# One block of column tiles per chunk in a fused recurrent-attention and expert kernel

### What does this kernel compute?

```python
# attention, chunk by chunk, for each batch and head
o_inter = einsum('bhid,bhde->bhie', qb * exp(lb)[..., None], S)          # the state's share
A = einsum('bhid,bhjd->bhij', qb, kb) * exp(where(mask, lb_i - lb_j, -inf))
o_intra = einsum('bhij,bhjd->bhid', A, vb)                                # the values
kd = kb * exp(tot - lb)
S = exp(tot) * S + einsum('bhjd,bhje->bhde', kd, vb)                      # the state's new products
...
o = o * rsqrt(mean(o * o, -1) + 1e-6) * norm_weight                       # sums of squares
s = o @ Wo.T
# experts: x_in = x[bidx, top-k idx]
h = silu(x_in @ w_gate.T) * (x_in @ w_up.T)
out = zeros.at[bidx, idx].add(gating * (h @ w_down.T))
x = x + s * silu(out)
```

### What was edited?

The values of all 16 heads of a chunk become one block, on every fourth step. The state's share, the sums of squares (of the chunk before) and the state's new products are written as column tiles too and stand directly around it, ahead of the scores. Heads are placed in pairs of neighbours, so that the masks and the weights' order change with them; a fifth decay buffer and a second buffer for `kd` are made out of other tiles.

```diff
     MASKED = -1e30
+    DECS = 5
...
-    AFTER_GATE = {0: ("kt", 0, 0), 1: ("v", 0, 1), 2: ("u", 0, 0), 3: ("x", 0, 0), 4: ("kt", 0, 1),
-                  6: ("x", 0, 1), 7: ("u", 0, 1), 8: ("kt", 0, 2), 9: ("k", 1, 0), 10: ("k", 1, 1),
-                  11: ("q", 1, 0), 12: ("q", 1, 1), 13: ("u", 0, 2), 14: ("x", 0, 2), 15: ("x", 0, 3)}
-    AFTER_DOWN = {1: ("y", -1, 3), 5: ("y", 0, 0), 9: ("y", 0, 1), 13: ("y", 0, 2), 14: ("v", 1, 0)}
+    AFTER_GATE = {0: ("kt", 0, 0), 1: ("v", 0, 1), 2: ("kt", 0, 1), 3: ("x", 0, 0), 6: ("x", 0, 1), 7: ("kt", 0, 2),
+                  9: ("k", 1, 0), 10: ("k", 1, 1), 11: ("q", 1, 0), 12: ("q", 1, 1), 13: ("v", 1, 0),
+                  14: ("x", 0, 2), 15: ("x", 0, 3)}
+    AFTER_VALUES = {4: ("u", 0, 0), 8: ("u", 0, 1), 12: ("u", 0, 2)}
+    AFTER_DOWN = {1: ("y", -1, 3), 5: ("y", 0, 0), 9: ("y", 0, 1), 14: ("y", 0, 2)}
...
-                        act.activation(s_sb[ch % 2], m_ps[:, 0:D], ACT.Copy)
-                        act.activation(ms[:, ch:ch + 1], m_ps[:, D:D + 1], ACT.Copy).then_inc(m_read, 1)
+                        act.activation(s_sb[ch % 2], m_ps[:, 0:D], ACT.Copy).then_inc(m_read, 1)
...
-                    if t >= 4:
-                        act.wait_ge(av_done, t // 2 - 1)
+                    if t == 4:
+                        act.wait_ge(topk, TOP_STEPS + 2)
+                    if t >= DECS:
+                        act.wait_ge(av_done, (t - DECS) // NG + 1)
...
                     elif kind == "u":
                         for kk in range(KD):
-                            mm = pe.matmul(m_ps[:, kk * P:(kk + 1) * P], kd[:, kk * P:(kk + 1) * P],
-                                           v_pad[:, m, kk * G4:(kk + 1) * G4, 0:3:2, :], start=True, stop=True)
+                            for j in range(G4):
+                                rows = slice(PAIR * j, PAIR * (j + 1))
+                                mm = pe.matmul(m_ps[rows, kk * P:(kk + 1) * P], kds[m % 2][:, kk, rows],
+                                               v_pad[:, m, kk * G4:(kk + 1) * G4, 0:3:2, :], start=(kk == 0),
+                                               stop=True, skip_group_check=True)
...
-                        pe.wait_ge(sq_added, b * TPB + m + 1)
-                        mm = pe.matmul(m_ps[:, D:D + 1], sq[:, 0, :], one_col[:, :], start=True, stop=True)
...
+                def squares(ch):
+                    pe.wait_ge(sq_added, ch + 1)
+                    for j in range(G4):
+                        mm = pe.matmul(o_ps[PAIR * j:PAIR * (j + 1), D + ch:D + ch + 1], sq[:, 0, PAIR * j:PAIR * (j + 1)],
+                                       one_col[:, :], start=True, stop=True, skip_group_check=True)
+                    mm.then_inc(sq_summed, 1)
...
+                def values(ch):
                     b, c = ch // TPB, ch % TPB
+                    pe.wait_ge(m_read, order["v", b, c // 2] + 1)
+                    if ch >= 1:
+                        pe.wait_ge(o_lo, ch)
+                        squares(ch - 1)
+                    if c >= 1:
+                        pe.wait_ge(m_read, order["u", b, c - 1] + 1)
+                        pe.wait_ge(qs_done, b + 1)
+                        for k in range(KD):
+                            for j in range(G4):
+                                mm = pe.matmul(o_ps[PAIR * j:PAIR * (j + 1), k * P:(k + 1) * P],
+                                               state[:, k, PAIR * j:PAIR * (j + 1)],
                                                qs[b % 2][:, k, c * P:(c + 1) * P], start=(k == 0), stop=False,
                                                skip_group_check=True)
+                        mm.then_inc(inter_done, 1)
+                    pe.wait_ge(a_read, NG * (ch + 1))
+                    for kk in range(KD):
+                        for late in range(2):
+                            for j in range(G4):
+                                h = (kk * G4 + j) * 2 + late
...
-                    if u % 2 == 0 and 2 <= u <= TS:
-                        values(u // 2 - 1)
+                    if u % NG == 0 and NG <= u <= TS:
+                        values(u // NG - 1)
+                    if job_of("values", u):
+                        make(job_of("values", u))
+                    if u == TS + 1:
+                        pe.wait_ge(o_lo, NT)
+                        squares(NT - 1)
```

More of the change, by code:

```diff
@@ L223, in _ @@
                 pool.affine_select(out=block_mask[:, :, :, :], in_=block_mask[:, :, :, :], compare_op=ALU.is_ge,
-                                   fill=0.0, base=0, pattern=[[-HD, G4], [-HD * G4, 2], [0, HD]],
+                                   fill=0.0, base=0, pattern=[[-PAIR, G4], [-HD, 2], [0, HD]],
                                    channel_multiplier=1).then_inc(setup, 1)
@@ L227, in _ @@
                 pool.affine_select(out=block_mask[:, :, :, :], in_=block_mask[:, :, :, :], compare_op=ALU.is_ge,
-                                   fill=0.0, base=HD - 1, pattern=[[HD, G4], [HD * G4, 2], [0, HD]],
+                                   fill=0.0, base=HD - 1, pattern=[[PAIR, G4], [HD, 2], [0, HD]],
                                    channel_multiplier=-1).then_inc(setup, 1)
@@ L486, in mixed @@
     FIRST = [("k", 0, 0), ("k", 0, 1), ("q", 0, 0), ("q", 0, 1), ("v", 0, 0), ("v", 0, 1)]
-    AFTER_GATE = {0: ("kt", 0, 0), 1: ("v", 0, 1), 2: ("u", 0, 0), 3: ("x", 0, 0), 4: ("kt", 0, 1),
-                  6: ("x", 0, 1), 7: ("u", 0, 1), 8: ("kt", 0, 2), 9: ("k", 1, 0), 10: ("k", 1, 1),
-                  11: ("q", 1, 0), 12: ("q", 1, 1), 13: ("u", 0, 2), 14: ("x", 0, 2), 15: ("x", 0, 3)}
-    AFTER_DOWN = {1: ("y", -1, 3), 5: ("y", 0, 0), 9: ("y", 0, 1), 13: ("y", 0, 2), 14: ("v", 1, 0)}
+    AFTER_GATE = {0: ("kt", 0, 0), 1: ("v", 0, 1), 2: ("kt", 0, 1), 3: ("x", 0, 0), 6: ("x", 0, 1), 7: ("kt", 0, 2),
[3 more added lines that the diff above has]
+    AFTER_DOWN = {1: ("y", -1, 3), 5: ("y", 0, 0), 9: ("y", 0, 1), 14: ("y", 0, 2)}
+    PLACES = {"gate": AFTER_GATE, "values": AFTER_VALUES, "down": AFTER_DOWN}
     SPECIAL = {("gate", 1): None, ("gate", 3): None, ("down", 0): ("top", 0, 0), ("gate", 5): ("x", 0, 0)}
@@ L495, in job_of @@
             return SPECIAL[place, u]
-        table = AFTER_GATE if place == "gate" else AFTER_DOWN
-        if u % SB not in table:
+        if u % SB not in PLACES[place]:
             return None
-        kind, later, m = table[u % SB]
+        kind, later, m = PLACES[place][u % SB]
         b = u // SB + later
@@ L504, in mixed @@
     for u in range(LAST):
-        for where in ("gate", "down"):
+        for where in PLACES:
             if job_of(where, u):
@@ L527, in mixed @@
         lb_row = [sb(f"lb_row{s}", [P, HH, P]) for s in range(2)]
-        top_idx = sb("top_idx", [2 * B * E, CAP])
-        top_rev = sb("top_rev", [2 * B * E, CAP])
         k_f = sb("k_f", [P, KD, N])
@@ L532, in mixed @@
         kd = sb("kd", [P, D])
-        dec_both = sb("dec_both", [P, 2, G4, P])
-        dec = [dec_both[:, s, :, :] for s in range(2)] + [dec_more[:, s, :].rearrange("p (h n) -> p h n", h=G4) for s in range(2)]
+        kds = [kd[:, :].rearrange("p (k n) -> p k n", k=KD), k_f[:, :, (TPB - 1) * P:]]
+        dec_both, dec_last = sb("dec_both", [P, 2, G4, P]), sb("dec_last", [P, G4, P])
+        top_idx, top_rev = dec_last[:, 0, :], dec_last[:, 1, :]
+        batch_base = dec_last[:, 2, 0:B * E].rearrange("p (b e) -> p b e", b=B)
+        dec = [dec_both[:, s, :, :] for s in range(2)] + [dec_more[:, s, :].rearrange("p (h n) -> p h n", h=G4) for s in range(2)] \
+            + [dec_last[:, :, :]]
         state, sq = (small[:, n * D:(n + 1) * D].rearrange("p (k n) -> p k n", k=KD) for n in range(2))
@@ L551, in mixed @@
         idx_all = sb("idx_all", [P, E, B], I32)
-        batch_base = sb("batch_base", [P, B, E])
         f_at = [f32(w_r[:, b, :, :]).rearrange("p l n -> p (l n)")[:, 0:TPB * D] for b in range(B)]
@@ L613, in mixed @@
         s_step, o_sq, o_hi, o_lo = sem("s_step"), sem("o_sq"), sem("o_hi"), sem("o_lo")
-        s_out, sq_added = pair("s_out"), sem("sq_added")
+        s_out, sq_added, sq_summed = pair("s_out"), sem("sq_added"), sem("sq_summed")
         zero_set, zeroed, base_set = sem("zero_set"), sem("zeroed"), sem("base_set")
@@ L770, in _ @@
                         load_stacks((b + 1) * TPB)
-                    if u % NG == 2 and u >= 6 and (u - 6) // NG < NT:
-                        store_s((u - 6) // NG)
+                    if u % NG == 3 and u >= 7 and (u - 7) // NG < NT:
+                        store_s((u - 7) // NG)
                     if u == TS:
@@ L781, in _ @@
                             fetch_x(n)
-                        sp.wait_ge(av_done, TS // 2)
+                        sp.wait_ge(av_done, NT)
                         for n in range(6, B):
@@ L968, in decays @@
                 def decays(t):
-                    ch, g, p = t // NG, t % NG, t % 4
+                    ch, g, p = t // NG, t % NG, t % DECS
```

(44 more changed lines are left out.)

### What does the profiler show before the change?

How to read it: one execution, slowest core, us unless ns; L and a number is a source line. 1 busy time by engine, 2 the same in 40 slices (tenths; PEclk the granted TensorE clock), 3 DMA queues, 4 the chain that set the end, 5 groups by cost and what they waited for, 6 DMA issues and landing times.

```text
span 888.0 us, 15837 instructions
## 1 busy us (share of the span) xinstructions
PE 803.0 (90%) x5648; PEld 684.7 (77%) x5648; DVE 564.9 (64%) x1026; ACT 502.0 (57%) x1168; POOL 432.1 (49%) x393
## 2 busy tenths in 40 slices
PE   2764689999999999999999999999999999999950
PEld 1553578888888888888888888888888888888850
DVE  6586356656865676557655775567556866556567
ACT  5554664566556654565556654665466555654441
POOL 6657631556335652556165714564266625480321
PEclk9866699999999999999999999999999999999985
DMA  8757797668667776569576866677666848661949
GB/s 286 271 177 178 205 305 246 140 166 187 195 157 147 178 197 158 138 182 200 166 162 161 181 207 152 154 201 193 143 145 186 215 138 227 162 154 51 281 107 285
DMA packets 132847, 163.89 MB, mean 185 GB/s; under 512 B 11808, under 2 KB 102432, under 8 KB 132640
## 3 DMA queue, kind: packets, MB, share of 16 engines
q1 hardware_dynamic: 119904, 145.00, 56.1%
q0 software_dynamic: 12288, 16.79, 12.2%
q10 hardware_dynamic: 576, 1.09, 0.3%
HBM read 117.48 MB, written 45.35 MB: 183 GB/s over the span
## 4 chain that ended last, share of the span: by engine, by line
PE 62%; POOL 9%; DVE 8%; issue 5%; DMA 4%; ACT 4%; SPq 1%; another core or an unknown queue 1%; DVEq 0%; ACTq 0%; POOLq 0%
PE g_ps L1418 15%; PE up_ps L1418 14%; PE y_ps L1444 14%; DMA qk_dram<-qk_r 3%; POOL w_r L810 3%; PE a_ps L1384 3%; PE o_ps L1408 3%; POOL ffn_dram L840 3%; PE m_ps L1366 3%; PE m_ps L1344 2%; PE m_ps L1336 2%; POOL xg L828 2%; PE m_ps L1361 1%; ACT dec_both L979 1%; PE o_ps L1400 1%
## 5 line engine op out<-in xcount | busy, mean ns | idle before, releaser
L1444 PE MATMUL y_ps<-w_r,hid_r 128*128 128x256 f32 x1536 | 205.5, 283 | 1.5 <-DVE hid_r L1302 1.5
L1418 PE MATMUL g_ps<-xgt,w_r 128*128 128x512 f32 x768 | 201.6, 398 | 2.8 <-DVE sg L1288 2.8
L1418 PE MATMUL up_ps<-xgt,w_r 128*128 128x512 f32 x768 | 203.7, 400 | 0.0
L1288 DVE SCALAR_TENSOR_TENSOR sg<-sg,g_ps 128x512 f32<-128x512 f32 x128 | 87.5, 684 | 169.3 <-ACT sg L1072 165.3
L1444 PEld LDWEIGHTS y_ps<-w_r,hid_r 128*128 128x128 f32 x1536 | 192.9, 190 | 2.9 <-DVE hid_r L1302 2.1
L810 POOL TENSOR_TENSOR w_r<-w_raw,w_r 128x768 fp32r<-128x768 f32 x64 | 123.1, 1923 | 100.2 <-ACT w_r L999 99.9
L1418 PEld LDWEIGHTS up_ps<-xgt,w_r 128*128 128x128 f32 x768 | 138.2, 188 | 25.9
L1418 PEld LDWEIGHTS g_ps<-xgt,w_r 128*128 128x128 f32 x768 | 135.5, 189 | 25.9 <-POOL w_r L810 2.4
L1072 ACT ACTIVATE sg<-g_ps 128x512 f32<-128x512 f32 x128 | 76.5, 598 | 126.3 <-PE g_ps L1418 122.6
L840 POOL DMA_INDIRECT ffn_dram<-y_sb,idx_all x64 | 105.1, 1642 | 74.7 <-DVE y_sb L1216 58.9
L805 POOL TENSOR_SCALAR_AFFINE_SELECT lb_row<-lb_row 128x1024 f32<-128x1024 f32 x64 | 78.1, 1230 | 99.4 <-DMA lb_row<-lb_tiles 99.3
(11 more groups left out here) (235 smaller groups left out, 959.6 us busy)
## 6 DMA issues: line engine op xcount, KB each, us to landing
lb_row<-lb_tiles SPq DMA_DIRECT2D x64, 512.0 KB
w_raw<-w_experts SPq DMA_DIRECT2D x64, 384.0 KB
qk_dram<-qk_r SPq DMA_DIRECT2D x32, 512.0 KB, 4.3
k_st<-qk_dram SPq DMA_DIRECT2D x96, 128.0 KB, 3.4
arena<-qk_dram SPq DMA_DIRECT2D x192, 64.0 KB, 3.3
x_all<-x SPq DMA_DIRECT2D x8, 512.0 KB, 10.3
xn_dram<-xn SPq DMA_DIRECT2D x8, 512.0 KB, 3.9
e_row<-lb_tiles SPq DMA_DIRECT2D x64, 64.0 KB
```

The source lines that it names most:

```text
L1288: dve.scalar_tensor_tensor(out=sg[:, :], in0=sg[:, :], scalar=1.0, in1=g_ps[:, :], op0=ALU.add, op1=ALU.mult).then_inc(t_done, 1)
L1418: mm = pe.matmul(bank[:, :], w_r[:, m, a, at:at + P], xgt[:, b, k, half * 512:(half + 1) * 512], start=(j == 0 and k == 0), stop=(j == len ...
L1444: mm = pe.matmul(y_ps[:, j, :], hid_r[p][:, a, j * P:(j + 1) * P], w_r[:, m, b, DOWN:DOWN + D], start=(m == 0 and q == 0 and j % 2 == 0), ...
```

### What were the times without the change?

| what | value |
| --- | --- |
| median of three runs | 888.8 us |
| profiled execution, its own time | 889.7 us |
| its span | 888.0 us |
| TensorE matmul busy | 803.0 us (90%), 5648 instructions |
| TensorE weight loads busy | 684.7 us (77%) |
| VectorE busy | 564.9 us (64%) |
| ScalarE busy | 502.0 us (57%) |
| GpSimd busy | 432.1 us (49%) |
| TensorE's waits from 200 to 850 us, in total | 2.2 us |
| values (L1408), busy | 42.3 us, 1024 instructions |
| state's share (L1400) and new products (L1352), busy | 15.0 us each, 96 instructions each |
| sums of squares (L1369), busy | 9.1 us, 64 instructions |

### What did the forecast say?

TensorE was taken to bound the kernel. Per batch, chunk 0 saves 0.32 us, chunks 1 and 2 0.37 each, chunk 3 0.40; eight batches save 11.7, so 888.8 becomes 877.1. Predicted: 877.3 us, between 873.5 and 882.5.

### Faster or slower?

Run time went down by 2.2%.

The changed kernel takes 870.76 us (median of four, 868.19 to 871.62) against 889.04 us: 18.3 us less, a ratio of 0.978 (95% interval 0.977 to 0.980). The forecast was 877.3 with a range from 873.5; the change is faster than the whole range. The profiled execution took 868.19 us, its span is 866.4.

What follows compares the result with a forecast made beforehand.

Steps and rivals of the forecast that it cites:

- A passage costs 0.40 us: At each block of column tiles, changing between full-array and tiled work costs about 0.40 us, paid twice per chunk before.
- State's share and new products: The state's product costs 0.36 us, 90 ns per instruction; four tiles of 24 ns do the same work in 96.
- The squares as eight tiles cost 0.05 us more than before: In a chunk's cost after the change, squares as eight tiled instructions instead of two were charged 0.05 us.
- TensorE waits about 2 us in all, so its own pitch sets the end: Between 200 and 850 us TensorE waits about 2 us in all, so its own pace sets the end.
- A long run of tiles could go at 36 ns each and make the kernel slower: Strongest way to slower: in the merged block tiles take 36 ns, not 24, giving 895 us; slower had chance 0.07.
- 36 of 40 slices show TensorE nine tenths busy: In the profile before, 36 of 40 slices show TensorE nine tenths busy, so it bounds where the change acts.

### Why was the forecast right in direction and too small?

The main cause is the one forecast: the kernel is bound by TensorE's own pitch, and merging two blocks of column tiles into one removes one of two passages per chunk between full-array and tiled work. With the block split again, and all else as changed, the kernel took 880.20 us instead of 870.76, and TensorE stalled behind a block 58 times instead of 29. That is 9.4 of the 18.3 us. Two steps of the forecast failed, and made it too small: the sums of squares stood in its sum as a cost where they are a gain, and a wait that the change removes stood in it at nothing. A third error went the other way and hid part of the miss: it credited the passages with 2.4 to 3.4 us too much.

- *A passage costs 0.40 us.* Somewhat too large. It had been worked out by taking 24 ns for each tile out of a short block, from the length of a group of 16 loads. In the long block tiles start 27 ns apart, and a passage is 0.31 to 0.33. The 32 passages gave 9.4 to 10.4 us, where the forecast counted 12.8.
- *State's share and new products (the products with and for the attention's state) cost the same in either form* (four tiles of 24 ns against one instruction of 90). Right: with both back on the full array, in the places beside the block, the kernel took 871.23 us.
- *The squares as eight tiles cost 0.05 us more than before.* This is the first failing step, wrong with the sign reversed. The forecast took the 24 ns of a 128-column tile for tiles with one column. These start 11 ns apart, and behind a block eight of them add 0.04 us. What they replace cost not only its own 0.14 us: the gate products behind it took 1.47 us to the next start instead of 1.39. The squares alone as tiles brought the kernel before from 888.87 to 884.48 us, a gain of 4.4 us, where the forecast had charged 1.6 as a loss.
- *TensorE waits about 2 us in all, so its own pitch sets the end.* This is the second failing step. The 2 us are idle time of the matmuls, and the forecast's sum has no term for a wait that goes. Before, in each of seven batches the third y job (the attention's output product, one per chunk) stood behind VectorE's update of the state, which was late behind the next batch's queries. The waits table shows 0.21 us of idle matmuls a time; the starts show 0.54, 3.8 us in seven batches. The change moved the update to an earlier place and the y job a step later, and the wait is gone. Moving the y job alone, with the job for the next batch's v behind it, brought 1.8 us (about 1 to 4); in the profiled execution TensorE then waited once 1.25 us for ScalarE to take the result of the moved v job.
- *A long run of tiles could go at 36 ns each and make the kernel slower.* It did not; 27 ns held through 64 tiles.
- *36 of 40 slices show TensorE nine tenths busy.* Misread: the page before has 32. The others lie at the start and the end, and nothing in the sum hangs on it.

The parts measured one by one, 9.4 + 4.4 + 1.8, make 15.6 of the 18.3 us. By the batch it is 1.3 for the merging, about 0.55 for the squares and 0.54 for the wait as the starts have it (0.3 to 0.5 with the y job moved alone), 2.4 of the 2.5. Of the whole time some 2 to 3 us are not told apart from the spread and from the experiments' own small waits.

The Trainium skill, "TensorEngine Tiling (Array Packing)", Key Properties, says that changing the tiling mode drains TensorE, while going from tile to tile does not. The changed kernel's trace agrees: around one block in mid-run (479.2 to 481.2 us) a stall of 0.2 us of the loads stands behind it and one of 0.35 ahead of it, and none between the 72 tiles within. That the passage is more than the change of number format around a block is seen where float32 work on the full array goes over to float32 tiles: 0.53 us to the next start for four instructions that take 0.36 elsewhere.

### What carries over to other kernels?

Where one engine sets the pitch, count its changes of mode, and put work of one mode side by side. For the two products of the state the neighbours mattered and the form did not, so try the order before rewriting the products. Cost an instruction from the starts of its neighbours, and include what the one behind it loses: for the y job that stood behind the state's update, the matmuls' idle time in the waits table (0.21 us) was two fifths of what the starts show (0.54), and the loads' (0.41) three quarters. A price per tile belongs to one number of columns (here 27 ns with 128, 11 with one) and isn't to be carried to another.

### What did the runs show of the hardware?

- Column tiles with one moving column start 11 ns apart (eight in 0.09 us), those with 128 columns 27 ns. The Trainium skill, "TensorE: Matmul & The Clock Gate", Back-to-back issue gap, gives an issue floor of about 25 ns for 1 to 64 columns; for the eight tiles here the measurement is below it, and it decides.
- VectorE's subtraction for the low half of k, 128 x 512 and both inputs in SBUF, takes 0.68 us (median) in the changed kernel. In the kernel before it took 4.22 to 4.37 us in six batches, hidden in slack, and with the squares put back on the full array in the changed kernel 4.63 in five, where it cost TensorE 0.70 us a time. A long one began 0.2 us (before, at 413.37) or 0.6 us (408.26, squares back) ahead of GpSimd's subtraction for the weights, or 0.15 us behind its start (409.04, block split, 3.89 us), and ended 0.5 us after the mask that GpSimd runs next; in the changed kernel it ends 0.13 us ahead of GpSimd's start (403.14 and 403.27) and stays short. So the stall of some 4 us came and went with shifts of some tenths of a us. The Trainium skill, "SBUF — State Buffer", section "SBUF: two separate sides", says that VectorE with two SBUF inputs and GpSimd share a port pair that one holds for a whole instruction while the other is blocked. That the two overlap fits this. The order fits less well: by that section the one that starts first gets the pair, and by the records VectorE's began first in two of these three cases and was still the long one. No run here took either operation away, so the cause is not shown.
